# Two score products moved ahead of the ninth strip's transposes in a convolved-attention stage

### What is the reference?

```python
q = (x @ Wq).reshape(B, T, H, hd).transpose(0, 2, 1, 3)      # B 8, T 256, H 16, hd 16
k = (x @ Wk).reshape(B, T, H, hd).transpose(0, 2, 1, 3)
v = (x @ Wv).reshape(B, T, H, hd).transpose(0, 2, 1, 3)
attn = jnp.einsum('bhqd,bhkd->bhqk', q, k) * scale
...
attn0 = jnp.where(mask, 0.0, attn).reshape(1, B * H, T, T)
attn = lax.conv_general_dilated(attn0, kernels, window_strides=(1, 1),
           padding=((1, 1), (1, 1)), feature_group_count=B * H, ...).reshape(B, H, T, T)
attn = jnp.where(mask, -jnp.inf, attn)
p = jax.nn.softmax(attn, axis=-1)
out = jnp.einsum('bhqk,bhkd->bhqd', p, v)
```

### What was edited?

The first two score products of group n+2 leave the end of iteration n. They now stand behind the fourth turn (and, in odd iterations, behind the projection of the values), ahead of the fifth turn and of `turn_back`. What each product waits for is unchanged, and no instruction is added or removed.

```diff
                     if k == 3 and n % 2 == 1 and n // 2 + 1 < ROUNDS:
                         pe.wait_ge(masked, ENTRIES * (n + 2))
                         project_value(n // 2 + 1, 1)
+                    if k == 3 and n + 2 < QUADS:
+                        score(n + 2, 0)
+                        score(n + 2, 1)
                 if n >= 2:
                     turn_back(n - 2)
-                if n + 2 < QUADS:
-                    score(n + 2, 0)
-                    score(n + 2, 1)
```

### What did one profiled run look like?

How to read it: one execution, slowest core, us unless ns; L and a number is a source line. 1 busy time by engine, 2 the same in 40 slices (tenths; PEclk the granted TensorE clock), 3 DMA queues, 4 the chain that set the end, 5 groups by cost and what they waited for, 6 DMA issues and landing times. The chain is left out here.

```text
span 2154.0 us, 40331 instructions
## 1 busy us (share of the span) xinstructions
PE 1797.7 (83%) x13585; PEld 1333.9 (62%) x13585; DVE 1025.9 (48%) x3515; ACT 948.4 (44%) x2276; POOL 744.4 (35%) x904
## 2 busy tenths in 40 slices
PE   6849999998679999986699989964966977897593
PEld 5736775666446666655699755653845865555593
DVE  2461223653356666644100279836455447983323
ACT  3642231342336656563333447653434444765220
POOL 1003202110167666621110344203546737531223
PEclk9959999998789999997799999976987998998597
DMA  4314213000041111101799644363786766433393
GB/s 150 119 42 137 64 45 99 25 20 11 25 62 35 44 39 37 45 2 47 297 342 343 196 106 114 88 229 121 208 202 210 166 145 135 93 76 126 123 349 124
DMA packets 171221, 260.78 MB, mean 121 GB/s; under 512 B 23056, under 2 KB 136592, under 8 KB 166928
## 3 DMA queue, kind: packets, MB, share of 16 engines
q1 hardware_dynamic: 150960, 208.65, 30.1%
q0 software_dynamic: 16704, 45.64, 9.4%
q10 hardware_dynamic: 3360, 3.93, 0.7%
HBM read 181.46 MB, written 37.75 MB: 102 GB/s over the span
## 5 line engine op out<-in xcount | busy, mean ns | idle before, releaser
L508 POOL DMA_INDIRECT weights_xg<-xn_rows,token_of x197 | 189.7, 963 | 423.6 <-DVE token_of L698 169.6
L1893 ACT ACTIVATE heads_probsT<-heads_ps_e 128x512 f32<-128x512 f32 x256 | 148.4, 597 | 70.8 <-PE heads_ps_e L1736 64.0
L2468 DVE CUSTOM_DVE_ANT_0 heads_mixes<-heads_ps_c,heads_mask_add 128x256 f32<-128x256 f32 x256 | 99.7, 418 | 95.3 <-PE heads_ps_c L2207 95.3
L2332 ACT COPY heads_probsT<-heads_ps_t 128x512 f32<-128x512 f32 (+1 forms) x160 | 85.4, 545 | 130.8 <-PE heads_ps_t L2232 126.9
L1047 PE MATMUL experts_ps_g<-weights_w,experts_xT 128*128 x504 | 135.3, 392 | 1.8 <-issue 1.0
L1070 PE MATMUL experts_ps_y<-weights_w,experts_hT 128*128 (+1 forms) x486 | 133.6, 383 | 1.1 <-DVE experts_y L1132 1.1
L2319 ACT ACTIVATE heads_mixes<-heads_mixes,heads_least 128x256 f32<-128x256 f32 x288 | 119.0, 502 | 16.0 <-DVE heads_least L2468 15.8
L1712 PE MATMUL heads_ps_m<-heads_stackK,heads_stackQ 96*128 96x256 bf16 x512 | 100.7, 282 | 25.4 <-DMA heads_stackQ<-heads_q_pieces 13.0
L1104 ACT ACTIVATE experts_silu<-experts_ps_g 128x128 f32<-128x128 f32 (+1 forms) x165 | 53.1, 322 | 153.3 <-PE experts_ps_u L1052 81.5
L2207 PE MATMUL heads_ps_c<-heads_S,heads_band 32*32 32x512 f32 x3072 | 111.7, 611 | 0.0
L1736 PE MATMUL heads_ps_e<-heads_stackQ,heads_stackK 99*128 99x256 bf16 x512 | 100.5, 279 | 4.9 <-ACT heads_probsT L1893 4.3
(11 more groups left out here) (441 smaller groups left out, 4352.3 us busy)
## 6 DMA issues: line engine op xcount, KB each, us to landing
experts_w<-in_experts_dram SPq DMA_DIRECT2D x23, 2180.0 KB, 10.2
weights_w<-in_experts_dram SPq DMA_DIRECT2D x32, 768.0 KB, 6.4
weights_w<-in_experts_dram SPq DMA_DIRECT2D x14, 1536.0 KB
y_rows<-experts_y SPq DMA_DIRECT2D x125, 128.0 KB, 2.5
heads_stackK<-heads_k_pieces SPq DMA_DIRECT2D x192, 64.0 KB, 2.7
heads_stackQ<-heads_q_pieces SPq DMA_DIRECT2D x192, 64.0 KB, 2.7
weights_w<-in_experts_dram SPq DMA_DIRECT2D x8, 1088.0 KB, 5.2
xn_rows<-xn SPq DMA_DIRECT2D x4, 2048.0 KB, 7.5
```

The lines of the kernel that those rows point to most:

```text
L508: pool.indirect_dma_start(self.xg[:, u, :], None, xn_dram, bass.IndirectOffsetOnAxis(ap=tb.token_of[:, j:j + 1], axis=0)).then_inc(self.x_ ...
L1893: act.activation(probsT[:, h, :], ps_e[:, h % 2, :], ACT.Exp).then_inc(exped, 1)
L2468: v.tensor_tensor_reduce(out=mixes[:, n % 2, at, :], in0=got, in1=mask_add[:, at, :], scale=1.0, scalar=-NEG_BIG, op0=ALU.add, op1=ALU.min ...
```

### How fast was the old version?

| | before |
|---|---|
| median of 3 runs | 2148.87 us (2145.21 to 2152.25) |
| profiled execution, its own time | 2155.83 us |
| profiled execution, its span | 2154.0 us |
| TensorE matmuls busy, whole span | 1797.7 us (83%) |
| TensorE weight loads busy, whole span | 1333.9 us (62%) |
| VectorE busy, whole span | 1025.9 us (48%) |
| ScalarE busy, whole span | 948.4 us (44%) |

### What did the forecast say?

TensorE's in-order queue was taken to bound the stage. Delays of 0.66 us (even) and 0.95 us (odd), 15 iterations each, sum to 24 us on 2148.9, about 2173 us; predicted 2172 us, range 2160 to 2181.

### What happened to the run time?

The edit cost 0.84% of the run time.

The changed kernel takes 2167.35 us in the median of four runs (2162.5 to 2172.43), the kernel before 2149.74 us in four (2145.21 to 2152.25). The ratio is 1.0084 with a 95% interval of 1.0059 to 1.0109: slower by 17.6 us.

What follows compares the result with a forecast made beforehand.

Steps and rivals of the forecast that it cites:

- What bounds the stage: TensorE's queue bounds this stage with short waits between products; everything behind the mix follows in order, so delays add.
- The even iterations: Head 1's product waits for VectorE's multiplication, ending 0.9 us after the fifth turn's old start; the mix comes 0.66 us later.
- The odd iterations: Head 1's product also waits for ScalarE's copy of the projected values; the mix comes about 0.95 us later.
- The step that was mis-sized: Head 1's product takes half of four loads' 0.48 us, then 1.05 us from fifth turn's load to mix.
- The count: 15 even and 15 odd iterations lose 0.66 and 0.95 us each, 24 us in all.
- The way to the other side: VectorE's multiplication early enough: products fill even iterations' idle, up to 0.44 us each in 15, about 2142 us; faster: 0.03.

### Why was the prediction right on the direction and cause, and about a third too high in the sum?

The main cause of the measured 17.6 us is that the fifth turn (the ninth strip's transposes) was put behind a wait in TensorE's queue. Head 1's score product may start only when its PSUM bank has been emptied, by VectorE's last masking in even iterations and by ScalarE's copy of the values in odd ones. ScalarE's copy of the fifth turn, and with it the next mix (the product of the probabilities with the values) and convolution, waits along. Moving head 1's product alone cost all of it (2167.8 us against 2148.1), and moving head 0's alone cost none (2146.4 us). With both products between the fifth turn and `turn_back` the kernel took 2147.9 us, and the stage was 2.0 us longer than before. The stage's length is taken from the first to the last of the ninth strip's score rows throughout.

- **What bounds the stage.** The prediction took TensorE's order to bound it, so that a later mix delays everything behind it. This held: the stage grew by 17.6 us, as much as the median, while TensorE's busy time in it changed by 1.3 us, from 326.2 to 327.5. The Trainium skill states in "TensorE: Matmul & The Clock Gate", section "Step-by-step: what each phase is for", that weight loads can be pulled ahead while the "MATMULs themselves stay in program order". The trace agrees on the order: in the even iteration read after the change, the fifth turn's matmuls start at 780.06 us, behind head 1's, which were released at 779.83. Its load was not pulled ahead of the waiting product either: it starts at 779.95, 5.06 us after the ninth strip's scores (774.89), where before the change it came 4.01 us after them (788.63 to 792.64).
- **The even iterations.** The prediction had head 1 held until VectorE's multiplication ends, and the loads show 0.99 us of idle released by it. When that multiplication was put 0.34 us earlier, the even iteration became 0.34 us shorter, which shows the wait as the limit.
- **The odd iterations.** The prediction had head 1 held until ScalarE has copied the values out. The product's row names that copy, and these iterations grew by 0.76 us; they did not move (12.97 us) when only VectorE's multiplication came earlier. No run moved that copy alone.
- **The step that was mis-sized** is the way from head 1's start to the mix. The prediction gave the product 0.22 us ahead of the fifth turn and took 1.05 us from the turn to the mix, so 0.66 and 0.95 us of delay. Measured are 0.12 us (779.83 to 779.95) and 0.95 us (779.95 to 780.90), in odd iterations 0.96. The delays were 0.45 and 0.76 us, each about 0.2 us less than forecast. The 0.22 was half the time of four loads in a row; here two took 0.12 to the next. The 1.05 came from the 1.13 us of an odd iteration before the change, with 0.08 taken off for ScalarE still busy with the values. The trace of the kernel before shows little of the difference there: ScalarE's copy started 0.58 us after the turn's load (783.12 to 783.70), against 0.53 after the change (779.95 to 780.48). The other 0.13 us lie between the copy's start and the mix (0.55 against 0.42), where the four score matmuls still stood ahead of the mix on TensorE. Whether these or something else took it is not shown.

```profile
783.66 0.66 PE L2183 MATMUL heads_ps_s<-heads_stackK,heads_stackQ 96*128 96x256 bf16 x4
783.70 0.38 ACT L2332 COPY heads_probsT<-heads_ps_t 128x256 f32<-128x256 f32 x1
```

- **The count.** The prediction let 15 even and 15 odd iterations lose. Iteration 0 has no strips to turn, so only 14 even ones did. The 29 others at about 0.2 us and this one at 0.66 are the roughly 6.5 us by which the sum of 24 us was above the measured 17.6.
- **The way to the other side** was that the products would fill even iterations' idle time and save up to 0.44 us in each, a size that the prediction does not work out. Head 0's product moved alone did fill it, but saved half of that: an even iteration took 9.71 to 9.76 us, against 9.93 to 9.98 before, and an odd one 12.29 against 12.22. The stage became 2.1 us shorter, and the time was 0.9988 of before with an interval that reaches 1.0: hardly more than can be measured.

Why `turn_back` itself is not to blame: in the kernel with both products between the fifth turn and `turn_back`, it still stood behind the same wait, and 15.6 of the 17.6 us were gone. In an even iteration its loads came 5.06 us after the ninth strip's scores there (789.15 to 794.21), against 4.75 before (788.63 to 793.38) and 5.28 with the change (774.89 to 780.17), and yet the iteration took 9.86 us, less than the 9.94 before.

### What carries over to other kernels?

Idle time in an in-order queue can be filled only by work that is ready in it: head 0's product was, and moved alone it shortened the even iterations by about 0.2 us; head 1's was not, and with it moved too they became 0.45 us longer. Before moving work up, look up in the timeline when its latest producer ends, and what stands behind it in the queue; if another engine needs that, put the wait behind it. Read the gain or loss from the length of the stage in the trace, not from the difference of two profiled spans, when other stages run at a granted clock that moves.

### What did the hardware show that was not expected?

After its wait, head 1's two loads and the step to the next took 0.12 us (779.83 to 779.95), where head 0's two loads of the same kind in that iteration are shown at 0.21 us (778.63). The wait alone does not explain it, as head 0's loads in the odd iteration, with no wait shown, took 0.13 us (792.11). The traces do not settle where the difference comes from. Also, behind the stage, where the program is the same, the part to the end of the span took 1212.0 us at a mean granted clock of 0.87 in one execution and 1200.5 us at 0.89 in another. That is 11.5 us, two thirds of the effect under study.
